# Cutting a layernorm tile into four stages and issuing them between matmul groups

## The chip, the cores and the metric

The kernel runs as one program on all 8 cores of one Trainium2 chip. Each core computes two of the 16 sequences and nothing is exchanged between cores. The metric is the device time of the slowest core in microseconds.

## What is computed

A sequence is 2048 tokens of width 1024. Four residual steps are applied, each on a layernorm of the current activations:

```
def _layernorm(x, axis=-1, eps=1e-5):
    m = jnp.mean(x, axis=axis, keepdims=True)
    v = jnp.var(x, axis=axis, keepdims=True)
    return (x - m) / jnp.sqrt(v + eps)
...
    x = x + _L0_attn_a_ref(_layernorm(x, axis=-1), L0_attn_a_w_qkv, L0_attn_a_w_proj, L0_attn_a_b_proj)
    x = x + _L0_ffn_ref(_layernorm(x, axis=-1), L0_ffn_w_gate, L0_ffn_w_up, L0_ffn_w_down)
    x = x + _L0_attn_b_ref(_layernorm(x, axis=-1), L0_attn_b_proj_qk_w, L0_attn_b_proj_qk_b, L0_attn_b_proj_v_w, L0_attn_b_proj_v_b, L0_attn_b_in_proj_w, L0_attn_b_in_proj_b, L0_attn_b_out_proj_w, L0_attn_b_out_proj_b)
    x = x + _L0_ffn_ref(_layernorm(x, axis=-1), L0_ffn_w_gate, L0_ffn_w_up, L0_ffn_w_down)
```

Attention A is a full softmax over 2048 keys of width 1024. Attention B works in segments of 4 tokens with 8 heads of 128. The feed-forward part has a hidden width of 3072.

## The kernel before

The activations lie in SBUF with features on the partitions: XF (float32) and XN (bf16, normalized), each as 8 chunks of 128 features by 2048 tokens. Work goes in tiles of 512 tokens, so one operand tile is 128x512 and one layernorm tile has 8 of them. AR is a large bf16 area for weights and intermediates, WB holds streamed weights, PS is the whole PSUM as 8 banks.

There is no scheduler. A recording layer (`Sched`, L35) takes the instructions in the order in which the Python code calls it and appends each to the list of its engine. Every engine then runs its own list in order. Dependencies are waits on counters: TensorE, VectorE and ScalarE count their finished steps in "t", "v" and "s", and a wait is always "counter at least n". So the place at which a helper is called fixes both the place of its instructions in each engine's list and, where it reads the current count, what it waits for.

A layernorm tile (`ln_tile`, L233 to L294) is one chain through three engines:

- VectorE casts 8 chunks of XF to bf16 (L237). TensorE sums them over the partitions with a column of ones, 8 matmuls into bank 6 (L241, recorded at L96). ScalarE scales the row of means (L244). TensorE spreads it over the partitions with one matmul (L247, also L96).
- VectorE subtracts it from 8 chunks (L253), ScalarE squares each (L264), TensorE sums the squares, 8 matmuls into bank 7 (L270). The subtractions wait for this count:

```
            bcm1 = ("t", sch.cnt["t"])
```

- ScalarE takes Ln (L276) and Exp (L280) of the row of variances, TensorE spreads the result (L283, recorded at L96), VectorE copies it to SBUF (L286).
- VectorE multiplies 8 chunks by it (L290).

**Start of attention A** (L381 to L415). In the first sequence three waves of matmuls (`emit_mwave`, L329) compute a weight product from wqk: 48, 48 and 32 matmuls, evacuated by VectorE (L351). Layernorm tile 0 stands between the first two waves and tile 1 between the last two. Then POOL writes the product to DRAM (L395) and loads the weights wvT for the value projection (L405). The rest is tile 2, `emit_vproj(0)`, tile 3, `emit_vproj(1)` to `(3)`. One `emit_vproj` is 8 groups of 8 matmuls in banks 0 to 5, each evacuated by ScalarE (L374). In the second sequence the waves are absent (the product is read back) and tiles 0, 1 and 2 follow each other directly. After the last `emit_vproj` comes the projection with the product (L457).

**Attention B** (L892 to L1061). The four tiles of 512 tokens are processed in two phases: phase 1 of tile b is its layernorm and 24 units of 8 matmuls (q, k and v projections: `proj_unit`, `vtm_unit`), phase 2 is 5 units of scores and softmax (`b_scores`, `b_tail`) and 8 units of output projection. `weave` (L1045) mixes phase 1 of tile b with phase 2 of tile b-1 in proportion to the lengths of their lists:

```
                tgt = (i2 + 1) * n1 // n2
                while i1 < tgt:
                    l1[i1]()
                    i1 += 1
                l2[i2]()
```

Tiles 1, 2 and 3 are woven in this way in each sequence, six times in all. `b_scores` is 8 small matmuls (L915) and an Exp on ScalarE (L929). `b_tail` is a mask on VectorE (L939), 8 matmuls with ones (L947), Ln (L958), Exp (L965), two spreading matmuls (L969, recorded at L96), a multiplication (L975), 8 matmuls with v (L984) and a copy (L1002).

The feed-forward layers call `ln_tile` too, between their first units (L632 to L644).

Of the kernel before, what the change touches and what calls it, by code (L numbers as in the profile page):

```python
# [11 lines left out]
ALU = mybir.AluOpType  # L12
# [4 lines left out]
CH = 8  # L17
# [117 lines left out]
def build(taps=None):  # L135
# [23 lines left out]
    with ExitStack() as ctx:  # L159
# [72 lines left out]

        def ln_tile(src_t0, dst_fn, dst_keys_fn):  # L233
            casts = []
            for c in range(CH):
                m = ev(sch, "vector",
                       (lambda _c=c: (lambda e: e.tensor_copy(  # L237
                           dst_fn(_c), xf(_c, src_t0, TT))))(),
                       wkeys=dst_keys_fn(c), rkeys=xfkeys(c, src_t0, TT), inc="v")
                casts.append(m)  # L240
            mm_group(sch, [(bank(6, 0, 1), ones_col, dst_fn(c)) for c in range(CH)],  # L241
                     banks=[6], waits=[casts[-1], sch.rd["cbf"]])
            s1m = ("t", sch.cnt["t"])
            mubf = ev(sch, "scalar", lambda e: e.activation(  # L244
                ROW[0:1, 0:512], bank(6, 0, 1), AF.Copy, scale=1.0 / 1024.0),
                rbanks=[6], wkeys=[("row", 0)], waits=[s1m], inc="s")
            mm_group(sch, [(bank(6), ones_row, ROW[0:1, 0:512])], banks=[6],  # L247
                     reads=[("row", 0)], waits=[mubf])
            bcm1 = ("t", sch.cnt["t"])
            tmarks = []  # L250
            for c in range(CH):
                m = ev(sch, "vector",
                       (lambda _c=c: (lambda e: e.scalar_tensor_tensor(  # L253
                           dst_fn(_c), xf(_c, src_t0, TT), 1.0, bank(6),
                           ALU.bypass, ALU.subtract)))(),
                       rbanks=[6], rkeys=xfkeys(c, src_t0, TT), waits=[bcm1], inc="v")
                for k in dst_keys_fn(c):
                    sch.wrote(k, m)
                tmarks.append(m)
            for c in range(CH):  # L260
                sqk = ("sq", c % 2)
                sqh = SQ[:, 512 * (c % 2):512 * (c % 2) + 512]
                sqm = ev(sch, "scalar",
                         (lambda _c=c, _h=sqh: (lambda e: e.activation(  # L264
                             _h, dst_fn(_c), AF.Square)))(),
                         wkeys=[sqk], waits=[tmarks[c]], inc="s")
                w = [sqm] + (sch.wqw(("ps", 7)) if c == 0 else [])
                mm = sch.op("tensor",
                            (lambda _h=sqh, _st=(c == 0), _sp=(c == CH - 1):
                             (lambda e: e.matmul(bank(7, 0, 1), ones_col, _h,  # L270
                                                 start=_st, stop=_sp)))(),
                            waits=w, inc="t")
                sch.read(sqk, mm)
            s2m = ("t", sch.cnt["t"])
            sch.wrote(("ps", 7), s2m)
            lnv = ev(sch, "scalar", lambda e: e.activation(  # L276
                ROWF[0:1, :], bank(7, 0, 1), AF.Ln, scale=1.0 / 1024.0,
                bias=MISC[0:1, MC_EPS:MC_EPS + 1]),
                rbanks=[7], wkeys=[("rowf",)], waits=[s2m, sch.rd["misc"]], inc="s")
            rr = ev(sch, "scalar", lambda e: e.activation(  # L280
                ROW[0:1, 512:1024], ROWF[0:1, :], AF.Exp, scale=-0.5),
                rkeys=[("rowf",)], wkeys=[("row", 1)], waits=[lnv], inc="s")
            mm_group(sch, [(bank(7), ones_row, ROW[0:1, 512:1024])], banks=[7],  # L283
                     reads=[("row", 1)], waits=[rr])
            bcm2 = ("t", sch.cnt["t"])
            rsb = ev(sch, "vector", lambda e: e.tensor_copy(SQ[:, 0:512], bank(7)),  # L286
                     rbanks=[7], wkeys=[("sq", 0)], waits=[bcm2], inc="v")
            for c in range(CH):
                t2 = ev(sch, "vector",
                        (lambda _c=c: (lambda e: e.tensor_tensor(  # L290
                            dst_fn(_c), dst_fn(_c), SQ[:, 0:512], ALU.mult)))(),
                        rkeys=[("sq", 0)], waits=[rsb], inc="v")
                for k in dst_keys_fn(c):
                    sch.wrote(k, t2)  # L294
# [17 lines left out]
        for s_i in range(NSEQ):  # L312
# [43 lines left out]
            def emit_ln1(g):  # L356
                ln_tile(TT * g,
                        (lambda _g=g: (lambda c: xn(c, TT * _g, TT)))(),
                        (lambda _g=g: (lambda c: xnslot(S * c + TT * _g, TT)))())

            def emit_vproj(tg):
                grp = [(tt, h2) for tt in range(4) for h2 in range(2)]
                for wave in (grp[:6], grp[6:]):
                    for gi, (tt, h2) in enumerate(wave):
# [49 lines left out]
            for tg in range(1, NG):  # L414
                emit_vproj(tg)  # L415
# [783 lines left out]
```

How the kernel before makes its waits and increments, by code:

```python
        def emit(e, _fn=fn, _w=tuple(w), _inc=inc, _n=n):  # L60
            for sname, v in _w:
                e.wait_ge(sems[sname], v)
            instr = _fn(e) if _fn is not None else None
            if _inc is not None:
                instr.then_inc(sems[_inc], _n)
```

## Time and profile before

| what | us |
|---|---|
| median of 3 runs | 4804.82 |
| the three runs | 4780.22, 5324.36, 4804.82 |
| the profiled execution | 4800.02 |
| its span on the slowest core (core 4), first to last instruction | 4798.5 |
| spans of the eight cores | 4736.6 to 4798.5 |
| busy on that core: TensorE, ScalarE, VectorE, POOL | 3993.1, 1006.0, 898.5, 181.7 |

All times of the trace are microseconds from the start of that span, on core 4. The first sequence runs from 0 to about 2490, the second from there to the end. The profile names an instruction by engine, line, operation and operands; PE is TensorE's matmul, PEld its weight load, DVE VectorE, ACT ScalarE, POOL GpSimd. Many matmuls are recorded at L96, the line of the helper `mm_group`, and are told apart by their operands: "PS<-XN,CBF" are the sums of a layernorm, "PS<-ROW,CBF" its two spreading matmuls, "PS<-AR,XN" the value projection in attention A.

### The profile page before, as it was taken

How to read it: one execution, taken by the hardware profiler on the slowest of the kernel's cores; microseconds unless marked ns; L12 is line 12 of the kernel's file. 1: busy time of each engine (PE TensorE's matmuls, PEld its weight loads, DVE VectorE, ACT ScalarE, POOL GpSimd, SP SyncE). 2: the span in 40 equal slices, each digit the busy share in tenths (PEclk: the TensorE clock that was granted, in tenths of full speed). 3: DMA queues.
4: the chain of work that ended last, by engine and by line, in shares of the span. 5: the costliest groups of instructions: out<-in, count | busy, mean ns of one | idle time of the engine just before them, and what ended most of it. 6: DMA issues, size and time to landing. Idle time of an engine off the chain costs nothing.

```text
span 4798.5 us, 48680 instructions; the slowest of 8 cores (4736.6 to 4798.5 us)
## 1 busy us (share of the span) xinstructions
PE 3993.1 (83%) x17728; PEld 1679.8 (35%) x17728; DVE 898.5 (19%) x1568; ACT 1006.0 (21%) x1504; POOL 181.7 (4%) x346
## 2 busy tenths in 40 slices
PE   4799977999587776699975999859999677759999
PEld 1333322444233332244431334314444233314444
DVE  2200022211011222312113000132111222231211
ACT  1331112110033332211003321131100333231100
POOL 0000000000000000000000000000000000000000
PEclk7888987999788887699986889969999787769999
DMA  4200011222710000022352001102222100003233
GB/s 106 44 1 6 13 18 22 40 36 36 122 54 0 1 0 9 14 38 37 64 114 69 1 1 18 18 6 39 40 36 64 38 1 1 9 1 44 38 55 84
DMA packets 67443, 160.56 MB, mean 33 GB/s; under 512 B 7056, under 2 KB 7184, under 8 KB 65552
## 3 DMA queue, kind: packets, MB, share of 16 engines
q0 software_dynamic: 49248, 123.82, 16.0%
q1 hardware_dynamic: 17968, 33.63, 2.3%
q8 instruction: 153, 2.51, 0.2%
q14 instruction: 74, 0.61, 0.0%
HBM read 239.26 MB, written 25.19 MB: 55 GB/s over the span
## 4 chain that ended last, share of the span: by engine, by line
PE 80%; ACT 7%; DVE 5%; DMA 4%; issue 3%; ACTq 0%; DVEq 0%; POOL 0%; POOLq 0%; SPq 0%
PE PS L96 55%; PE PS L676 14%; PE PS L513 5%; PE PS L554 2%; PE PS L270 2%; ACT SQ L264 2%; DMA AR<-wb 1%; DVE XN L237 1%; DVE XN L290 1%; DMA AR<-wqk 1%; DVE WB L975 1%; ACT WB L965 1%; ACT PS L958 1%; PE PS L984 1%; ACT WB L929 1%
## 5 line engine op out<-in xcount | busy, mean ns | idle before, releaser
L96 PE MATMUL PS<-XN,WB 128*128 128x512 bf16 x6144 | 1363.3, 385 | 65.0 <-DVE XN L290 62.2
L96 PEld LDWEIGHTS PS<-XN,WB 128*128 128x128 bf16 x6144 | 607.1, 99 | 821.5 <-issue 121.9
L676 PE MATMUL PS<-AR,WB 128*128 128x512 bf16 x3072 | 663.7, 379 | 4.5 <-DVE AR L625 4.5
L625 DVE SCALAR_TENSOR_TENSOR AR<-PS,SQ 128x512 bf16<-128x512 f32 x384 | 265.5, 691 | 1118.3 <-PE PS L96 1071.0
L619 ACT ACTIVATE SQ<-PS 128x512 bf16<-128x512 f32 x384 | 229.3, 597 | 1046.3 <-PE PS L96 1046.1
L96 PE MATMUL PS<-AR,XN 128*128 128x512 bf16 x1792 | 441.8, 400 | 7.9 <-DMA AR<-wvT 5.9
L676 PEld LDWEIGHTS PS<-AR,WB 128*128 128x128 bf16 x3072 | 300.3, 98 | 367.9 <-issue 6.3
L96 PE MATMUL PS<-AR 128*128 128x512 bf16 x1408 | 353.7, 412 | 14.4 <-DVE AR L290 11.7
L96 PE MATMUL PS<-XN,AR 128*128 128x512 bf16 x1280 | 327.6, 419 | 13.6 <-DVE XN L290 13.6
L513 PE MATMUL PS<-AR 128*128 128x512 bf16 x1024 | 255.7, 396 | 19.6 <-DVE MISC L524 15.6
L96 PEld LDWEIGHTS PS<-AR,XN 128*128 128x128 bf16 x1792 | 170.5, 101 | 241.5 <-issue 106.1
L96 PE MATMUL PS<-XN,CBF 128*1 128x512 bf16 x224 | 93.2, 591 | 162.7 <-DVE XN L237 162.7
L270 PE MATMUL PS<-SQ,CBF 128*1 128x512 bf16 x256 | 146.2, 577 | 91.4 <-ACT SQ L264 88.2
L96 PEld LDWEIGHTS PS<-AR 128*128 128x128 bf16 x1408 | 147.0, 105 | 205.9 <-issue 67.3
L96 PEld LDWEIGHTS PS<-XN,AR 128*128 128x128 bf16 x1280 | 134.8, 106 | 195.9 <-issue 95.1
L693 DVE SCALAR_TENSOR_TENSOR XF<-PS,XF 128x512 f32<-128x512 f32 x128 | 79.4, 682 | 595.6 <-PE PS L676 595.6
L96 PE MATMUL PS<-ROW,CBF 1*128 1x512 bf16 x192 | 87.1, 454 | 113.0 <-ACT ROW L280 81.6
L244 ACT ACTIVATE ROW<-PS 1x512 bf16<-1x512 f32 x32 | 18.8, 587 | 723.2 <-PE PS L96 723.2
L253 DVE SCALAR_TENSOR_TENSOR XN<-XF,PS 128x512 bf16<-128x512 f32 x224 | 136.3, 679 | 168.1 <-PE PS L96 168.1
L264 ACT ACTIVATE SQ<-XN 128x512 bf16<-128x512 bf16 x224 | 136.6, 629 | 73.0 <-DVE XN L253 51.3
L591 POOL DMA_DIRECT2D WB<-wg x96 | 50.7, 528 | 2377.4 <-PE PS L96 1460.7
L484 ACT ACTIVATE AR<-PS 128x512 bf16<-128x512 f32 x128 | 76.4, 597 | 277.4 <-PE PS L96 277.4
(93 smaller groups left out, 1812.6 us busy)
## 6 DMA issues: line engine op xcount, KB each, us to landing
WB<-wg POOLq DMA_DIRECT2D x96, 256.0 KB, 3.8
WB<-wu POOLq DMA_DIRECT2D x96, 256.0 KB, 4.7
WB<-wdc POOLq DMA_DIRECT2D x96, 256.0 KB, 5.9
XF<-x SPq DMA_DIRECT2D x8, 2048.0 KB, 18.4
y<-XF SPq DMA_DIRECT2D x64, 256.0 KB, 4.7
AR<-wb POOLq DMA_DIRECT2D x5, 2048.0 KB, 31.6
WB<-wpc POOLq DMA_DIRECT2D x32, 256.0 KB, 3.8
fw<-AR POOLq DMA_DIRECT2D x1, 6144.0 KB, 19.8
```

The lines of the kernel that those rows point to most:

```text
L96: (lambda e: e.matmul(_o, _l, _r, start=_st, stop=_sp)))(),
L253: (lambda _c=c: (lambda e: e.scalar_tensor_tensor(dst_fn(_c), xf(_c, src_t0, TT), 1.0, bank(6), ALU.bypass, ALU.subtract)))(),
L264: (lambda _c=c, _h=sqh: (lambda e: e.activation(_h, dst_fn(_c), AF.Square)))(),
L270: (lambda e: e.matmul(bank(7, 0, 1), ones_col, _h, start=_st, stop=_sp)))(),
L484: (lambda _kt=kt, _b=b: (lambda e: e.activation(ar(PT_B + 512 * _kt, 512), bank(_b), AF.Exp, scale=A_SCALE)))(),
L513: (lambda e: e.matmul(_o, _l, _r, start=_st, stop=_sp)))(),
L554: (lambda e: e.matmul(PS[:, 512 * (_ob + _ih):512 * (_ob + _ih) + 512], wbs(_sl, 128 * _rc, 128), ar(O_B + 1024 * _rc + 512 * _ih, 512), s ...
L591: (lambda _c=c, _sl=slot: (lambda e: e.dma_start(out=wbs(_sl), in_=d_wg[_c])))(),
L619: (lambda _bg=bg, _h=sqh: (lambda e: e.activation(_h, bank(_bg), AF.Silu, scale=DEQ)))(),
L625: (lambda e: e.scalar_tensor_tensor(ar(S * _c + TT * _g, TT), bank(_bu), DEQ, _h, ALU.mult, ALU.mult)))(),
L676: (lambda e: e.matmul(bank(_b), wbs(_sl, 128 * (_c % 8), 128), ar(S * _c + TT * _g, TT), start=(_c == 0), stop=(_c == HHC - 1))))(),
L693: (lambda _ec=ec, _g=g, _b=bb + g: (lambda e: e.scalar_tensor_tensor(xf(_ec, TT * _g, TT), bank(_b), DEQ, xf(_ec, TT * _g, TT), ALU.mult, ...
```

## The change

`ln_tile` becomes `ln_stages`, which returns four functions, a to d, with the four parts of the list above. The instructions and their operands are the same. `ln_tile` now calls the four in turn, so the feed-forward layers are as before. `emit_vproj` is called by halves, each 4 groups of 8 matmuls in banks 0 to 3. Two places use the stages apart: the start of attention A, where they are called between waves and between halves of the value projection, and attention B, where the four stages are four entries of the phase 1 list, so that its length goes from 25 to 28.

```diff
+        def ln_stages(src_t0, dst_fn, dst_keys_fn):
+            st = {}
+
+            def stage_a():
...
+                mm_group(sch, [(bank(6), ones_row, ROW[0:1, 0:512])], banks=[6],
+                         reads=[("row", 0)], waits=[mubf])
+
+            def stage_b():
+                bcm1 = ("t", sch.cnt["t"])
...
+                st["s2m"] = ("t", sch.cnt["t"])
+                sch.wrote(("ps", 7), st["s2m"])
+
+            def stage_c():
+                lnv = ev(sch, "scalar", lambda e: e.activation(
...
+                st["rsb"] = ev(sch, "vector",
+                               lambda e: e.tensor_copy(SQ[:, 0:512], bank(7)),
+                               rbanks=[7], wkeys=[("sq", 0)], waits=[bcm2], inc="v")
+
+            def stage_d():
...
+            return [stage_a, stage_b, stage_c, stage_d]
+
         def ln_tile(src_t0, dst_fn, dst_keys_fn):
...
+            for f in ln_stages(src_t0, dst_fn, dst_keys_fn):
+                f()
...
-            def emit_vproj(tg):
+            def emit_vproj(tg, half):
                 grp = [(tt, h2) for tt in range(4) for h2 in range(2)]
-                for wave in (grp[:6], grp[6:]):
...
+                wave = grp[:4] if half == 0 else grp[4:]
...
                 emit_mwave(waves[0])
-                emit_ln1(0)
+                LT[0][0]()
                 emit_mwave(waves[1])
-                emit_ln1(1)
+                LT[0][1]()
                 emit_mwave(waves[2])
+                LT[0][2]()
+                LT[0][3]()
                 dma(sch, "gpsimd",
...
-                emit_ln1(0)
-                emit_ln1(1)
+                for f in LT[0]:
+                    f()
...
-            emit_ln1(2)
-            emit_vproj(0)
-            emit_ln1(3)
+            LT[1][0]()
+            LT[1][1]()
+            emit_vproj(0, 0)
+            LT[1][2]()
+            LT[1][3]()
+            LT[2][0]()
+            emit_vproj(0, 1)
+            LT[2][1]()
+            emit_vproj(1, 0)
+            LT[2][2]()
+            LT[2][3]()
+            LT[3][0]()
+            emit_vproj(1, 1)
+            LT[3][1]()
+            emit_vproj(2, 0)
+            LT[3][2]()
+            LT[3][3]()
+            emit_vproj(2, 1)
+            emit_vproj(3, 0)
+            emit_vproj(3, 1)
...
             def build_ph1(b):
-                units = [lambda b=b: ln_tile(
+                units = list(ln_stages(
                     TT * b, (lambda c: breg(b, "xnb", 512 * c, 512)),
-                    (lambda c: bkeys(b, "xnb", 512 * c, 512)))]
+                    (lambda c: bkeys(b, "xnb", 512 * c, 512))))
```

What that does to the lists of the engines is seen at three places. The first is TensorE's list at the start of attention A in the first sequence, after the third wave of matmuls. Before ("XN,CBF" sums of a layernorm, "ROW,CBF" a spreading matmul, "SQ,CBF" sums of squares, "AR,XN" value projection):

```order
L337 MATMUL PS<-AR 128x512 x32
L96 MATMUL PS<-XN,CBF 1x512 x8
L96 MATMUL PS<-ROW,CBF 128x512
L270 MATMUL PS<-SQ,CBF 1x512 x8
L96 MATMUL PS<-ROW,CBF 128x512
L96 MATMUL PS<-AR,XN 128x512 x64
L96 MATMUL PS<-XN,CBF 1x512 x8
L96 MATMUL PS<-ROW,CBF 128x512
L270 MATMUL PS<-SQ,CBF 1x512 x8
L96 MATMUL PS<-ROW,CBF 128x512
L96 MATMUL PS<-AR,XN 128x512 x192
```

The same list after the change, from the third wave to the projection of the second half of tile 1 (the lines of the file have shifted: L356 was L337, L277 was L270):

```order
L356 MATMUL PS<-AR 128x512 x32
L96 MATMUL PS<-ROW,CBF 128x512
L96 MATMUL PS<-XN,CBF 1x512 x8
L96 MATMUL PS<-ROW,CBF 128x512
L277 MATMUL PS<-SQ,CBF 1x512 x8
L96 MATMUL PS<-AR,XN 128x512 x32
L96 MATMUL PS<-ROW,CBF 128x512
L96 MATMUL PS<-XN,CBF 1x512 x8
L96 MATMUL PS<-ROW,CBF 128x512
L96 MATMUL PS<-AR,XN 128x512 x32
L277 MATMUL PS<-SQ,CBF 1x512 x8
L96 MATMUL PS<-AR,XN 128x512 x32
```

The bursts of 64 and 192 projection matmuls have become five of 32 and one of 96, and tile 1, which stood between the second and third waves, has moved behind the third.

The second place is ScalarE's list in the same stretch, after the change (L393 evacuates the projection, L271 squares, L285 is Ln, L290 Exp, L248 the row of means):

```order
L248 ACTIVATE ROW<-PS 1x512
L271 ACTIVATE SQ<-XN 128x512 x8
L393 ACTIVATE AR<-PS 128x512 x4
L285 ACTIVATE ROWF<-PS,MISC 1x512
L290 ACTIVATE ROW<-ROWF 1x512
L248 ACTIVATE ROW<-PS 1x512
L393 ACTIVATE AR<-PS 128x512 x4
L271 ACTIVATE SQ<-XN 128x512 x8
L393 ACTIVATE AR<-PS 128x512 x4
L285 ACTIVATE ROWF<-PS,MISC 1x512
L290 ACTIVATE ROW<-ROWF 1x512
```

Before, Ln and Exp stood directly behind the 8 squares of their tile. Now the 4 evacuations of a half projection stand between the squares and Ln, and in tiles 2 and 3 another 4 stand ahead of the squares.

The third place is TensorE's list in attention B, where phase 1 of tile 1 is woven with phase 2 of tile 0, before (L915 scores, L947 the ones of the softmax, L984 with v, "AR" alone the q projection):

```order
L270 MATMUL PS<-SQ,CBF 1x512 x8
L96 MATMUL PS<-ROW,CBF 128x512
L915 MATMUL PS<-XN 128x128 x8
L96 MATMUL PS<-AR 128x512 x16
L915 MATMUL PS<-XN 128x128 x8
L947 MATMUL PS<-WB,CBF 1x128 x8
L96 MATMUL PS<-WB,CBF 128x512 x2
L984 MATMUL PS<-WB,XN 128x128 x8
L96 MATMUL PS<-AR 128x512 x16
```

and after (L950 was L915, L982 was L947, L1019 was L984):

```order
L277 MATMUL PS<-SQ,CBF 1x512 x8
L950 MATMUL PS<-XN 128x128 x8
L96 MATMUL PS<-ROW,CBF 128x512
L950 MATMUL PS<-XN 128x128 x8
L982 MATMUL PS<-WB,CBF 1x128 x8
L96 MATMUL PS<-WB,CBF 128x512 x2
L1019 MATMUL PS<-WB,XN 128x128 x8
L96 MATMUL PS<-AR 128x512 x16
```

The first scores have moved ahead of the spreading matmul, and the first pair of q units (16 matmuls), which stood between the first and the second scores, has moved behind the first tail.

## Rows read from the trace of the kernel before

**Rows 1.** The page, chain that ended last, share of the span by engine.

```profile
PE 80%; ACT 7%; DVE 5%; DMA 4%; issue 3%; ACTq 0%; DVEq 0%; POOL 0%; POOLq 0%; SPq 0%
```

**Rows 2.** Windows: start:end, length, busy of PE, PEld, DVE, ACT, POOL, clock, DMA.

```profile
76.80:80.00 3.20, 3.20 (x9) 1.16 (x9) 2.86 (x8) 0.00 (x0) 0.00 (x0) 0.51 0.02 5
80.00:88.80 8.80, 8.80 (x41) 3.80 (x39) 0.61 (x2) 0.00 (x0) 0.00 (x0) 1.00 0.00 0
2536.00:2595.00 59.00, 28.09 (x54) 5.11 (x54) 26.90 (x58) 21.70 (x34) 0.00 (x0) 0.50 0.28 74
2630.00:2668.00 38.00, 37.88 (x177) 17.04 (x175) 0.00 (x0) 13.13 (x22) 0.00 (x0) 1.00 0.00 0
```

**Rows 3.** Timeline, tile 1 in sequence 2: start, us, engine, line, operation, [idle before].

```profile
2559.00 3.57 PE L96 MATMUL PS<-XN,CBF 128*1 128x512 bf16 x8 [6.57 <-DVE XN L237]
...
2563.51 0.58 PE L96 MATMUL PS<-ROW,CBF 1*128 1x512 bf16 x1 [0.93 <-ACT ROW L244]
2564.19 4.87 DVE L253 SCALAR_TENSOR_TENSOR XN<-XF,PS 128x512 bf16<-128x512 f32 x8 [5.34 <-PE PS L96]
2571.56 0.68 ACT L276 ACTIVATE ROWF<-PS,MISC 1x512 f32<-1x512 f32 x1 [0.83 <-PE PS L270]
...
2573.21 0.58 PE L96 MATMUL PS<-ROW,CBF 1*128 1x512 bf16 x1 [1.75 <-ACT ROW L280]
...
2574.76 2.77 DVE L290 TENSOR_TENSOR XN<-XN,SQ 128x512 bf16<-128x512 bf16 x8
...
2580.36 3.57 PE L96 MATMUL PS<-XN,CBF 128*1 128x512 bf16 x8 [6.57 <-DVE XN L237]
```

**Rows 4.** Timeline, start of attention A in sequence 1.

```profile
53.44 4.47 DVE L351 CAST AR<-PS 128x512 bf16<-128x512 f32 x6 [50.10 <-PE PS L337]
...
66.52 0.58 PE L96 MATMUL PS<-ROW,CBF 1*128 1x512 bf16 x1 [2.22 <-ACT ROW L244]
...
76.80 12.06 PE L337 MATMUL PS<-AR 128*128 128x512 bf16 x48
...
93.75 2.76 DVE L237 CAST XN<-XF 128x512 bf16<-128x512 f32 x8
...
111.19 8.48 PE L337 MATMUL PS<-AR 128*128 128x512 bf16 x32
...
122.76 2.82 DVE L237 CAST XN<-XF 128x512 bf16<-128x512 f32 x8
...
124.00 0.68 POOL L406 DMA_DIRECT2D AR<-wvT  x1
...
146.38 16.54 PE L96 MATMUL PS<-AR,XN 128*128 128x512 bf16 x64 [5.85 <-DMA AR<-wvT]
...
163.06 0.60 ACT L374 ACTIVATE AR<-PS 128x512 bf16<-128x512 f32 x1 [1.13 <-PE PS L96]
...
175.46 43.58 PE L96 MATMUL PS<-AR,XN 128*128 128x512 bf16 x192
```

**Rows 5.** Timeline, value projection in sequence 2 and the burst behind it.

```profile
2595.08 15.88 PE L96 MATMUL PS<-AR,XN 128*128 128x512 bf16 x64
...
2610.89 1.89 PE L96 MATMUL PS<-XN,CBF 128*1 128x512 bf16 x8
...
2623.72 44.82 PE L96 MATMUL PS<-AR,XN 128*128 128x512 bf16 x192
```

**Rows 6.** Timeline, attention B: first woven tile, and (last row) the second.

```profile
1493.26 1.03 PE L915 MATMUL PS<-XN 128*128 128x128 bf16 x8
1494.44 1.11 ACT L929 ACTIVATE WB<-PS,MISC 128x1024 bf16<-128x1024 f32 x1 [1.95 <-PE PS L915]
1496.98 1.22 DVE L939 SCALAR_TENSOR_TENSOR WB<-WB,CBF 128x1024 bf16<-128x1024 bf16 x1
1497.21 4.91 PE L96 MATMUL PS<-AR 128*128 128x512 bf16 x16 [2.92 <-DVE AR L290]
...
1504.32 0.61 PE L947 MATMUL PS<-WB,CBF 128*1 128x128 bf16 x8 [1.75 <-ACT WB L929]
...
1613.78 6.34 PE L96 MATMUL PS<-XN,AR 128*128 128x512 bf16 x16 [2.92 <-DVE XN L290]
```

More of the change, by code:

```diff
@@ L231, in build @@
         sch.rd["bv2"] = bv2m
-        def ln_tile(src_t0, dst_fn, dst_keys_fn):
[L234 to L294, printed above, removed]
@@ new lines, in build @@
+            LT = {g: ln_stages(TT * g,
+                               (lambda _g=g: (lambda c: xn(c, TT * _g, TT)))(),
+                               (lambda _g=g: (lambda c: xnslot(S * c + TT * _g, TT)))())
+                  for g in range(NG)}
+            def emit_vproj(tg, half):
+                grp = [(tt, h2) for tt in range(4) for h2 in range(2)]
+                wave = grp[:4] if half == 0 else grp[4:]
+                for gi, (tt, h2) in enumerate(wave):
+                    b = gi
+                    rds = [k for kk in range(CH) for k in xnslot(S * kk + TT * tg, TT)]
+                    rds += arslot(WVT_B, 8192)
+                    gm = mm_group(sch,
+                                  [(bank(b), xn(k, TT * tg + 128 * tt, 128),
+                                    ar(WVT_B + 1024 * k + 512 * h2, 512))
+                                   for k in range(CH)],
+                                  banks=[b], reads=rds, waits=[wvld])
+                    ev(sch, "scalar",
+                       (lambda _tg=tg, _tt=tt, _h2=h2, _b=b: (lambda e: e.activation(
+                           ar(V_B + 1024 * (4 * _tg + _tt) + 512 * _h2, 512),
+                           bank(_b), AF.Copy)))(),
+                       rbanks=[b],
+                       wkeys=arslot(V_B + 1024 * (4 * tg + tt) + 512 * h2, 512),
+                       waits=[gm], inc="s")
@@ L408, in build @@
                        wkeys=arslot(WVT_B, 8192))
-            emit_ln1(2)
-            emit_vproj(0)
-            emit_ln1(3)
+            LT[1][0]()
[18 more added lines that the diff above has]
+            emit_vproj(3, 1)
             if s_i == 0:
                 tap("xn1", XN[:, :])
-            for tg in range(1, NG):
-                emit_vproj(tg)
-            if s_i == 0:
                 tap("v", AR[:, V_B:V_B + 16384])
```

76 lines of the change are left out of this document (56 added, 20 removed).

## The prediction

> **What bounds the kernel now.** I read the chain of waits first. TensorE holds 80% of the chain that ended last [rows 1], so a change matters where it lengthens or shortens TensorE's idle stretches. Next came the windows: in the dense stretches TensorE runs back to back at its full clock (177 matmuls in 38.00 us, 0.215 us each, granted clock 1.00), while through three layernorm tiles in a row the granted clock is 0.50, the lower of its two levels, 1.2 GHz [rows 2]. A layernorm tile therefore costs twice: TensorE waits for VectorE and ScalarE, and what it runs next starts slowly. Last came the timeline, for the links of one tile [rows 3]:
>
> - sums of a tile to its first spreading matmul: 2559.00 to 2563.51, 4.5 us;
> - from there to the subtractions 0.7, and from these to Ln 2564.19 to 2571.56, which is 7.4, or 7.25 to the end of the last matmul of squares, since Ln starts some 0.15 behind it;
> - Ln to the second spreading matmul: 1.65 us;
> - from that to the sums of the next tile (copy, 8 multiplications, 8 casts on VectorE): 2573.21 to 2580.36, 7.15 us.
>
> A spreading matmul is over and the next burst begins 0.5 us after its start.
>
> **What the order allows.** Each engine runs its list in order, so a projection burst covers a stage only if the stage's work on VectorE or ScalarE is neither behind the burst's evacuations nor made to wait for it. Of the four stages little passes. Stage a must finish on TensorE before the burst behind it. Stage b reads the count of "t" where it is called: in tiles 2 and 3 that is after a burst of 32, so the subtractions wait for that burst, though their data were ready before it. In stage c Ln stands behind the 4 evacuations of the burst ahead. Only stage d and the next tile's casts need no burst, and in the new order they stand directly ahead of the sums that wait for them.
>
> **Start of attention A, second sequence.** Up to the end of tile 1's squares, at 2571.4 (Ln at 2571.56 [rows 3]), nothing changes. From there:
>
> - A burst of 32 takes 32 x 0.215 = 6.9 us and its slow start. The bursts of 48, 32, 64, 192 and 192 [rows 4, 5] took 1.7, 1.6, 2.8, 2.3 and 3.5 us more than at 0.215 each; I take 2.3. In the first of them the clock was 0.51 for 3.2 us, then 1.00 [rows 2]. So 9.2 us behind squares. Behind stage a, where 3.6 us of sums have just run, I take 1.3, between nothing and 2.3: 8.2 us.
> - Behind a burst the last evacuation starts 0.15 us later and takes 0.60 [rows 4], then comes Ln: 0.8 + 1.65 = 2.45 us to the spreading matmul. Then 7.15 to the next sums, 4.5 to the next spreading matmul, 0.5. With the burst: 9.2 + 2.45 + 7.15 + 4.5 + 0.5 = 23.8 us.
> - The burst behind stage a with stage b after it: 8.2 + 0.1 + 7.25 = 15.5 us.
>
> Both occur twice (tiles 2 and 3): 78.6. Then the burst (2,0), 2.45 and 0.5: 12.15. Then 96 matmuls, 20.6 + 2.3 = 22.9. The sum is 113.7 us, which ends at 2685.1. Before, the projection ended at 2623.72 + 44.82, about 2668.4 after the overlap with the next group [rows 5]. **+16.7 us.** By parts: 7.15 of multiplications and casts between tiles 2 and 3 that lay beside `emit_vproj(0)` (the sums at 2610.89 followed without a wait [rows 5]), 3 x 0.65 for Ln behind an evacuation, 6.2 for four more slow starts (66.9 us in six bursts against 60.7 in two), and 1.7 for sums at the lower clock (3.57 against 1.89). What the 7.15 now bares has nothing beside it.
>
> **The same, first sequence.** Stage a of tile 0 is as before, its spreading matmul at 66.52, so wave 2 runs from 67.0 to 79.1 (12.06 us). VectorE's 6 evacuations come first (casts began 4.9 us after the wave's end, 93.75 against 88.9 [rows 4]), so the subtractions start at 84.0 and wave 3 at 91.2. It takes 8.48, to 99.7. Ln and Exp did run beside wave 3: this is the one place where a stage is covered, 2.2 us. Then 4 evacuations (122.76 against 119.7: 3.1 us) hold up the copy to 102.8; multiplications and casts of tile 1 take it to the sums at 109.2; 4.5 + 0.7 + 7.25 end its squares at 121.6. The weights wvT are late: POOL waits for the multiplications, till 106.4, issues the DRAM write and then wvT at 107.0. Before it was issued at 124.00 and matmuls began 22.3 us later [rows 4], so now at 129.4. TensorE waits 7.8 us for it, 1.9 more than before. Plus 113.7: 243.1 against 219.0 before (175.46 + 43.58, less the overlap, 218.9). **+24.2 us.** The excess over the second sequence is tile 1, which stood between two waves and now adds to the serial part what the waves used to hide of casts and multiplications, and wvT.
>
> **Attention B, six woven tiles.** Before [rows 6]: squares end at 1491.0, scores at 1493.26, then TensorE waits 2.92 us for the multiplications, 16 q matmuls from 1497.21, second scores, ones at 1504.32: 13.3 us. After: scores at once, 1.0; Exp 0.15 + 1.11; Ln behind it on ScalarE, 0.1 + 1.65 to the spreading matmul; 0.76 copy and 0.8 to the first multiplication, 2.7 for eight; the mask behind them 1.2 + 0.15; that is 9.6 us to the ones. The 16 q matmuls now follow the tail: 4.9, so 14.5 against 13.3. In the second tile they took 6.34 before [rows 6] and would take nearer 5.5 after, which turns +1.2 into +0.4. I take **+1.0 each, +6 in all**. Bounds: -2 each, if the slow q pairs fall from 6.34 to 16 x 0.215 = 3.4; +2.5 each, if they stay at 6.34 (9.6 + 6.34 against 13.3).
>
> **At no cost**: feed-forward (the same calls in turn), the first tile of attention B (nothing woven), banks 0 to 3 in place of 0 to 5 (ScalarE needs 0.60 of each 1.72 us group; if that cover went, each group would wait under 0.8 us, some 25 us over 32 groups a sequence).
>
> **The sum.** 16.7 + 24.2 + 6 = 46.9 on the profiled execution's 4800.0: **4847 us**. That execution lies 0.1% under the median of the runs, so no correction is made. The rise is 1.0%; a measurement of this kernel can tell some 2% from no change.
>
> **A rule weighed.** The Trainium skill, Perfetto Trace Analysis, Optimization Strategy, says that where the busiest engine changes between regimes, performance may be improved by interleaving them. The trace does show two regimes [rows 2]. By the rule the value projection would cover the stages beside it and the time would be that of the second rival.
>
> **Rivals.**
>
> - *The woven part gains*: the two chains in attention B overlap more than I count, -3 us for each of six instead of +1. For: TensorE's 2.92 us wait goes. Against: the mask then waits for the same multiplications. 4847 - 24 = 4823.
> - *The projection covers the stages* (not slower): in each sequence two stages b (7.25 each) and three stages c (2.45 each) lie beside bursts, 21.9 us: 4847 - 44 = 4803, no change. Against: the count that b waits for and ScalarE's order. It decides if subtractions start within a burst.
> - *The clock stays down* (slower): bursts of 32 could end before the clock rises, since the 16 matmuls at 1613.78 took 6.34 us, nearly all at the lower level [rows 6]. All 256 matmuls of a sequence at twice 0.215 cost 55 us a sequence, less the 12 of slow starts counted (4 x 2.3 + 2 x 1.3): 4847 + 2 x 43 = 4933. It decides where a burst of 32 takes over 12 us. Against: the clock rose 3.2 us into a burst [rows 2].
>
> **How the numbers follow.** The forecast's case 0.80, the woven gain 0.08, the cover 0.07, the clock 0.05. Bounds inside the forecast: nothing for the eight additional bursts or 3.5 for all twelve (-16, +18), attention B -18 or +9, scatter of a run 10 either way. Not all fall together: 4812 to 4882, which holds the woven gain and leaves out the cover and the clock. Over 2% slower (above 4901) takes the clock case; nothing reaches 2% faster but an unseen effect, 0.01.
>
> **What would show it.** Right: in tiles 2 and 3 VectorE's subtractions start within 0.2 us after a burst of 32 ends; Ln starts right behind an evacuation; PE waits about 6.6 us for L240 before the sums of tiles 1 to 3; five bursts of 32 of 8 to 10 us; the projection with the product starting at about 243 in the first sequence and 17 us later than before, counted from the first sums, in the second; TensorE waiting some 8 us for wvT; ones 9.6 us behind the squares in woven tiles. Wrong: subtractions inside a burst, or a burst of 32 above 12 us, or a total outside the range with feed-forward windows changed, since nothing there should move.

## The result and the profile after

The changed kernel takes 4822.42 us (median of its runs) against 4804.82. Its time is 1.0058 of the time before, 95% interval 1.003 to 1.0086, so it is slower by 0.3 to 0.9%, within the 2% of "no change". The forecast was 4847, range 4812 to 4882. A repetition in another comparison (e9 below) gave 1.0038, interval 1.002 to 1.0057. The ratios leave out runs in which one half of the chip, or both, ran at a lower granted clock, which happens with every kernel here and also in e8's profile; the medians contain them. Single profiles differ by up to 24 us in attention A of each sequence for a reason that is not the change (last section), so below I compare medians of the eight cores, or cores without such a stretch.

The page of the profile after, its share of the chain by engine, answers to [rows 1]: VectorE and the DMAs have gained a point each, TensorE has lost one.

```profile
PE 79%; ACT 7%; DVE 6%; DMA 5%; issue 3%; ACTq 0%; DVEq 0%; POOL 0%; POOLq 0%; SPq 0%
```

Where the time went can be read only by stage. This table is worked out from the records of all cores in each profile: medians of the eight, in us, between ScalarE instructions that both kernels have (rows of means, evacuations). "Start" is the span's start (sequence 1) or the first row of means (sequence 2) to the first evacuation of the projection with the product; "woven" is the three woven tiles. The last two columns are the fastest run of the kernel and the fastest run of the kernel before in the same comparison.

```
                         start     start     woven    woven    fastest  fastest
                         seq 1     seq 2     seq 1    seq 2    run      before
before                   221.6     129.4     414.4    413.5
changed                  247.4     142.8     407.9    409.0    4797.76   4777.18
e9 changed again         239.7     143.1     407.9    407.9    4779.46   4756.14
e1 start only            242.9     140.9     414.7    413.8    4789.21   4758.24
e2 woven part only       221.7     129.5     407.9    409.1    4749.61   4758.24
e3 whole tile, pair moved 222.1    129.3     404.3    403.8    4740.90   4758.24
e4 scores ahead alone    222.2     129.4     418.0    417.7    4765.05   4758.24
e5 count read at stage a 238.7     140.7     408.1    408.9    4776.77   4757.33
e6 Ln ahead of the burst 235.2     131.7     408.0    408.0    4765.67   4757.33
e7 casts ahead           192.4     120.3     414.4    412.5    4714.36   4757.33
e10 best                 190.1     121.0     404.1    403.9    4703.17   4756.14
```

Differences given in the text are medians of the eight cores' own differences from before. For the first start they count from its first row of means, where nothing else is said. So the changed kernel has +24.8, +13.1, -6.2 and -4.2.

Both starts of attention A lengthened, and both woven parts became shorter, which I had not forecast. The feed-forward layers changed by 2.2 us or less. The first start scatters: +24.8 here, +17.2 in e9 and +21.3 in e1, which have the same instructions there.

**Second sequence.** These are the rows of the timeline after (core 4) that answer to [rows 3, 5]:

```profile
2574.99 3.57 PE L96 MATMUL PS<-XN,CBF 128*1 128x512 bf16 x8 [6.57 <-DVE XN L240]
...
2587.38 8.49 PE L96 MATMUL PS<-AR,XN 128*128 128x512 bf16 x32
...
2596.02 0.60 ACT L393 ACTIVATE AR<-PS 128x512 bf16<-128x512 f32 x1 [1.13 <-PE PS L96]
2596.52 0.66 ACT L285 ACTIVATE ROWF<-PS,MISC 1x512 f32<-1x512 f32 x1
...
2598.16 0.37 PE L96 MATMUL PS<-ROW,CBF 1*128 1x512 bf16 x1 [2.28 <-ACT ROW L290]
...
2599.50 2.77 DVE L303 TENSOR_TENSOR XN<-XN,SQ 128x512 bf16<-128x512 bf16 x8
2602.19 2.76 DVE L240 CAST XN<-XF 128x512 bf16<-128x512 f32 x8
...
2605.10 3.57 PE L96 MATMUL PS<-XN,CBF 128*1 128x512 bf16 x8 [6.57 <-DVE XN L240]
...
2610.12 9.06 PE L96 MATMUL PS<-AR,XN 128*128 128x512 bf16 x32
...
2619.28 4.87 DVE L259 SCALAR_TENSOR_TENSOR XN<-XF,PS 128x512 bf16<-128x512 f32 x8 [14.33 <-PE PS L96]
...
2625.86 8.03 PE L96 MATMUL PS<-AR,XN 128*128 128x512 bf16 x32
```

Read them as one cycle. The burst at 2587.38 is over at 2595.9. Ln starts at 2596.52, right behind the last evacuation, though its data were ready 9 us before. Then TensorE waits 2.28 us for Exp and 6.57 us for multiplications and casts. The next burst runs from 2610.12 to 2619.18, and the subtractions start 0.1 us after it, having idled 14.33 us. Nothing of this cycle's chain lies beside a burst.

**First sequence**, the same view, answers to [rows 4]:

```profile
103.10 0.68 DVE L297 CAST SQ<-PS 128x512 bf16<-128x512 f32 x1
...
107.28 2.17 POOL L417 DMA_DIRECT2D fm<-AR  x1 [72.17 <-DVE XN L240]
109.45 0.54 POOL L427 DMA_DIRECT2D AR<-wvT  x1
...
109.48 3.21 PE L96 MATMUL PS<-XN,CBF 128*1 128x512 bf16 x8 [9.16 <-DVE XN L240]
...
132.70 8.72 PE L96 MATMUL PS<-AR,XN 128*128 128x512 bf16 x32 [11.11 <-DMA AR<-wvT]
```

The copy is at 103.10 (forecast 102.8) and the sums at 109.48 (109.2). The wait for wvT is 11.11 us instead of 7.8.

**Attention B**, second woven tile, TensorE's timeline, before and then after. First before, rows around the last one of [rows 6]:

```profile
1606.98 0.59 PE L270 MATMUL PS<-SQ,CBF 128*1 128x512 bf16 x1 [0.22 <-ACT SQ L264]
...
1628.27 5.95 PE L96 MATMUL PS<-XN,AR 128*128 128x512 bf16 x16
...
1656.72 5.38 PE L96 MATMUL PS<-XN,AR 128*128 128x512 bf16 x16
...
1672.74 1.89 PE L96 MATMUL PS<-AR 128*128 128x512 bf16 x8
1674.47 3.62 PE L96 MATMUL PS<-XN,AR 128*128 128x512 bf16 x16
...
1715.75 3.57 PE L96 MATMUL PS<-AR,CBF 128*1 128x512 bf16 x8 [4.85 <-DVE AR L237]
```

After:

```profile
1625.63 0.58 PE L277 MATMUL PS<-SQ,CBF 128*1 128x512 bf16 x1 [0.22 <-ACT SQ L271]
...
1635.53 1.01 PE L982 MATMUL PS<-WB,CBF 128*1 128x128 bf16 x8 [4.06 <-DVE WB L974]
...
1642.33 4.83 PE L96 MATMUL PS<-XN,AR 128*128 128x512 bf16 x16
...
1669.58 4.86 PE L96 MATMUL PS<-XN,AR 128*128 128x512 bf16 x16
...
1684.82 1.89 PE L96 MATMUL PS<-AR 128*128 128x512 bf16 x8
1686.54 5.34 PE L96 MATMUL PS<-XN,AR 128*128 128x512 bf16 x24
...
1731.27 3.57 PE L96 MATMUL PS<-AR,CBF 128*1 128x512 bf16 x8 [4.85 <-DVE AR L240]
```

From the last squares to the sums of the next tile it was 108.8 us and is 105.6, 3.1 less. It comes apart at three marks. Up to the first burst that follows a tail: 21.3 before, 16.7 after, since before a q pair of 6.34 us stood ahead of it (-4.6). From there to the first output projection (the "x8" row): 44.5 and 42.5, the pairs between the tails take 4.6 to 5.0 instead of 4.8 to 6.0 (-2.0). In the dense end: 43.0 and 46.4, since the displaced pair is done there, in two groups of 24 in place of 16 matmuls, at 1.72 us each (+3.4). A pair that took 6.34 us now takes 3.4.

### The profile page after: what moved, and what is told of

It is laid out like the page before. It is cut to its first block, busy times and chain, and to the rows that moved or that the text cites. A ratio compares the mean times of both kernels' runs of the same rounds, so it can differ in the third digit from the quotient of the medians.

```text
span 4821.9 us, 48683 instructions; the slowest of 8 cores (4764.8 to 4821.9 us)
## 1 busy us (share of the span) xinstructions
PE 3983.7 (83%) x17728; PEld 1680.6 (35%) x17728; DVE 898.2 (19%) x1568; ACT 1005.2 (21%) x1504; POOL 183.1 (4%) x346
## 4 chain that ended last, share of the span: by engine, by line
PE 79%; ACT 7%; DVE 6%; DMA 5%; issue 3%; ACTq 0%; DVEq 0%; POOL 0%; POOLq 0%; SPq 0%
PE PS L96 55%; PE PS L711 13%; PE PS L548 5%; PE PS L589 2%; ACT SQ L271 2%; PE PS L277 2%; DVE XN L303 1%; DMA AR<-wb 1%; DVE XN L240 1%; DMA AR<-wqk 1%; DVE WB L1010 1%; ACT WB L1000 1%; ACT PS L993 1%; PE PS L1019 1%; ACT WB L964 1%
## 5 line engine op out<-in xcount | busy, mean ns | idle before, releaser
L96 PE MATMUL PS<-AR,XN 128*128 128x512 bf16 x1792 | 447.2, 403 | 12.9 <-DMA AR<-wvT 11.1
L96 PE MATMUL PS<-AR 128*128 128x512 bf16 x1408 | 347.5, 407 | 2.7 <-ACT AR L1037 2.7
L548 PE MATMUL PS<-AR 128*128 128x512 bf16 x1024 | 249.3, 389 | 19.6 <-DVE MISC L559 15.6
L277 PE MATMUL PS<-SQ,CBF 128*1 128x512 bf16 x256 | 142.5, 563 | 97.9 <-ACT SQ L271 94.3
L248 ACT ACTIVATE ROW<-PS 1x512 bf16<-1x512 f32 x32 | 18.8, 587 | 729.9 <-PE PS L96 729.9
L271 ACT ACTIVATE SQ<-XN 128x512 bf16<-128x512 bf16 x224 | 136.1, 629 | 81.4 <-DVE XN L259 60.8
```

The costliest lines, as they stand in the source:

```text
L96: (lambda e: e.matmul(_o, _l, _r, start=_st, stop=_sp)))(),
L271: (lambda _c=c, _h=sqh: (lambda e: e.activation(_h, dst_fn(_c), AF.Square)))(),
L277: (lambda e: e.matmul(bank(7, 0, 1), ones_col, _h, start=_st, stop=_sp)))(),
L548: (lambda e: e.matmul(_o, _l, _r, start=_st, stop=_sp)))(),
```

## The experiments

**e1 and e2: one half of the change each.** e1 keeps the new start of attention A and calls `ln_tile` as one entry in attention B, as before. e2 does the opposite.

```diff
 e1:
             def build_ph1(b):
-                units = list(ln_stages(
+                units = [lambda b=b: ln_tile(
...
 e2:
-                LT[0][0]()
+                emit_ln1(0)
                 emit_mwave(waves[1])
-                LT[0][1]()
+                emit_ln1(1)
```

> Only the start of attention A is changed, the weave of attention B is as before. Stages are measured from the first row of means (ACT, mubf) to the first evacuation of the projection with the product: before 156 us in the first sequence and 129.4 in the second (medians of the eight cores), with the whole change 24.8 and 13.1 more. Theory (the two parts are independent, the start of attention A costs 33 to 38 us, the weave gives 10 back): these two stages +20 to +25 and +13, woven part 0, total 4815 to 4845 against 4780 to 4805 of before. Rival (the loss at the start of A comes with the changed clock history of the rest, or the gain of the weave depends on it): the stages differ from the whole change by more than 3 us outside the clock episodes.

> Only the weave of attention B is changed, the start of attention A is as before. Theory: the woven part (first row of means of the first woven tile to that of the next feed-forward layer, 414 us before) falls by 6.2 in the first sequence and 4.2 in the second as in the whole change, 10 us in all, and nothing else moves: 0.2% faster, 4768 to 4795. Rival (the prediction's +1 us for each woven tile, the shortening being an accident of the clock in that run): the woven part is 414 +/- 3 in both.

e1's fastest run is 31 us above the fastest one before, and its starts are +21.3 and +11.6, its woven part +0.4 and +0.2. e2 is 0.9981 of before (0.997 to 0.9992), its woven part -6.4 and -3.8 us, its starts unchanged. So the two halves have opposite signs, and my +6 for attention B has the wrong one. They add up as far as the scatter of the first start allows: +32.9 and -10.2 is +22.7, between the whole change's +19.5 in e9 and +27.5 in its first profile.

**e3 and e4: the two parts of the woven change apart.** Both have the start as before. In the woven part the change moves the first scores ahead of stage c, and it moves the q pairs behind the tails. e3 moves only the pair: all four stages come ahead of the first scores. e4 keeps the pairs where they were and moves only the scores.

```diff
 e3:
                     tgt = (i2 + 1) * n1 // n2
+                    if i2 == 0:
+                        tgt = 4 if n1 else 0
 e4:
                     tgt = (i2 + 1) * n1 // n2
+                    if n1 and i2 > 0:
+                        tgt = (i2 + 1) * (n1 - 3) // n2 + 3
```

> Start of attention A as before; in the weave the layernorm tile is issued whole ahead of the first scores, as before, but the first pair of q units keeps the late place that it has in the changed kernel. Theory (the gain comes from the pair, which leaves a stretch where 16 matmuls take 4.9 to 6.3 us for one where they take 3.5 and leaves ScalarE and VectorE waits to lie on each other; putting the first scores and their Exp ahead of Ln costs 2 us): squares end to the first ones of the softmax 7.5 us against 9.4 in the changed kernel and 13.3 before; woven part 18 to 24 us shorter than before over both sequences. Rival (the gain comes from the early scores): the woven part gains nothing, 0 +/- 3, or loses.

> Start of attention A as before; in the weave the first scores go ahead of Ln as in the changed kernel, but the first pair of q units stays between the first and second scores as before. Theory: the multiplications end 2.1 us later, and the pair and all behind it with them: squares end to the first ones 15.5 us against 13.3, woven parts 12 us longer in all, 4785 to 4815. Rival (early scores are the gain): woven parts 5 to 12 us shorter.

e3 is 0.9963 of before (0.9945 to 0.998), its woven parts -10.1 and -9.2 us. e4 is 1.0016 (1.0003 to 1.0029), its woven parts +3.6 and +4.9. Again they add up: -10.1 + 3.6 is -6.5 where e2 has -6.4, and -9.2 + 4.9 is -4.3 where it has -3.8. The gain is the pairs' place, and the scores in front of Ln cost something, 8.5 us over both sequences where I had expected 12. The ones came 7.3 to 7.5 us after the squares in e3 and 15.4 to 17.0 in e4 (expected 7.5 and 15.5). By tile, from the end of the squares to the end of the tile (median of the cores, first sequence):

```
            tile 1   tile 2   tile 3
before      111.1    112.5    104.2
changed     108.4    109.4    103.3
e3          108.2    109.4    100.2
e4          111.6    112.8    106.8
```

The scores cost 2.6 to 3.1 us in the third tile (e4 less before, the change less e3) and at most 0.5 in the other two. Why it is the third one I did not trace. Tile 1 took 108.7 on three of the eight cores before as well, core 4 among them, so the gain there is a median's: on core 4 it is 0.3 us.

**e5: the first lock.** The count that the subtractions wait for is stored at the end of stage a.

```diff
                          reads=[("row", 0)], waits=[mubf])
+                st["bcm1"] = ("t", sch.cnt["t"])
 
             def stage_b():
-                bcm1 = ("t", sch.cnt["t"])
+                bcm1 = st["bcm1"]
```

> The changed kernel with one edit: the count that stage b's subtractions wait for is read at the end of stage a and not at the start of stage b, so in tiles 2 and 3 they no longer wait for the burst of 32 between the two. Theory (ScalarE's order binds behind it: the squares stand behind the 4 evacuations of the burst, whose last ends 0.75 us after it, and the first square came 0.8 us after it anyhow): the subtractions start inside the burst, TensorE's squares end at most 0.5 us earlier, the start of attention A is 0 to 2 us shorter in each sequence than with the whole change. Rival (the count binds alone): the 5 us of subtractions are covered, 3 to 5 us less for each of two tiles, 6 to 10 us per sequence.

The timeline of e5, second sequence, core 5:

```profile
2588.20 8.90 PE L96 MATMUL PS<-AR,XN 128*128 128x512 bf16 x32
2588.38 4.87 DVE L260 SCALAR_TENSOR_TENSOR XN<-XF,PS 128x512 bf16<-128x512 f32 x8 [5.34 <-PE PS L96]
...
2597.26 0.60 ACT L394 ACTIVATE AR<-PS 128x512 bf16<-128x512 f32 x1 [1.13 <-PE PS L96]
2597.75 1.14 ACT L272 ACTIVATE SQ<-XN 128x512 bf16<-128x512 bf16 x2
...
2603.46 8.11 PE L96 MATMUL PS<-AR,XN 128*128 128x512 bf16 x32
```

The subtractions now lie within the burst, 4.87 us covered. From the burst's end to the next burst it is 6.4 us in both tiles, where the changed kernel (core 4) has 6.7 and 6.9: the gain is 0.3 and 0.5 us, because the squares stand behind the burst's evacuations on ScalarE. Over the start it is +10.9 in place of +13.1; most of what is left of that is in the last burst (96 matmuls in 20.89 us, 22.58 in the changed kernel). That part can't be put down to the edit: e1, whose start is the changed kernel's, has 20.89 too on five of its eight cores in this sequence, and is at +11.6. Taking the wait away opens one of two locks. It also answers the second rival's condition, "it decides if subtractions start within a burst": they do here, and the cover is still not there.

**e6: the second lock, at stage c.** Ln and Exp are called ahead of the burst, the spreading matmul and the copy behind it, for tiles 1 to 3.

```diff
             LT[1][1]()
+            LT[1][4]()
             emit_vproj(0, 0)
-            LT[1][2]()
+            LT[1][5]()
```

> The changed kernel with stage c cut in two: Ln and Exp are issued ahead of the burst of 32, the spreading matmul and the copy behind it (tiles 1 to 3, both sequences). Theory (ScalarE's order keeps Ln behind the evacuations, 2.3 us between the end of the burst and the spreading matmul): that wait goes, 3 x 2.3 us, the start of attention A 5 to 7 us shorter in each sequence than with the whole change, about 10 to 14 us in all. Rival (the wait is given back as a later wait for the VectorE chain or a slower start): under 2 us per sequence.

The timeline of e6, second sequence, core 4:

```profile
2593.12 8.23 PE L96 MATMUL PS<-AR,XN 128*128 128x512 bf16 x31
2593.28 0.68 ACT L285 ACTIVATE ROWF<-PS,MISC 1x512 f32<-1x512 f32 x1 [0.82 <-PE PS L277]
...
2601.29 0.38 PE L96 MATMUL PS<-ROW,CBF 1*128 1x512 bf16 x1
...
2608.25 3.57 PE L96 MATMUL PS<-XN,CBF 128*1 128x512 bf16 x8 [6.58 <-DVE XN L240]
...
2613.06 7.08 PE L96 MATMUL PS<-AR,XN 128*128 128x512 bf16 x32
```

Ln starts inside the burst and the spreading matmul follows it with no wait. The start of the second sequence is 131.7, only 1.9 above before and 11 under the changed kernel. The removed waits are 2.28, 2.56 and 2.28, in sum 7.1. Of the other 4, the last burst gives 1.4 to 1.7 (20.89 us on all eight cores, where the changed kernel has 22.2 to 22.6). The rest is in how long the bursts of 32 took, and that differs by core: behind stage a they ran in 7.08 us on core 4, 0.22 a matmul, but in 8.56 and 8.97 on core 6 of the same profile. In the first sequence the same three waits are gone, and the start, +14.2, is 3.0 us under e9's and 7.1 under e1's. So the waits are removed as expected, but what a start gains by it lay between 3 and 11 us, where I had expected 5 to 7 in each sequence.

**e7: what the order does cover.** Tiles are whole again, and the woven part is as before. The casts of the next tile stand ahead of a burst. The three waits between tiles 0 to 3 in the second sequence have 32, 32 and 64 projection matmuls beside them, and wvT is loaded right behind the weights wqk.

```diff
+            def cast(g):
+                LT[g][4]()
+            def rest(g):
+                for k in (5, 1, 2, 3):
+                    LT[g][k]()
...
+                cast(0)
                 emit_mwave(waves[0])
+                rest(0)
+                cast(1)
                 emit_mwave(waves[1])
+                rest(1)
+                cast(2)
                 emit_mwave(waves[2])
...
+                rest(0)
+                cast(1)
+                emit_vproj(0, 0)
+                rest(1)
+                cast(2)
+                emit_vproj(0, 1)
```

> Weave as before. At the start of attention A every layernorm tile is issued whole again from its sums on, but its casts stand ahead of the burst in front of it, the half projections (0,0) and (0,1) stand between tiles 0, 1 and 2 in the second sequence, and wvT is loaded right behind wqk. Theory (what the change bared is the copy, multiplications and casts, 7.15 us ahead of each sums, and what it could not cover is the rest of the chain): against before, start of A in the first sequence including the time to the first row of means 25 to 32 us shorter (9 + 9 + 8 for three tiles that no longer wait for evacuations and casts, 6 for wvT), in the second 9 to 13 shorter; 4715 to 4760. Rival (bursts pay their slow start again and VectorE, now fuller ahead of the subtractions, delays them): less than half of it.

It is 0.991 of before (0.9882 to 0.9939), with -29.4 us at the first start (6.9 of it ahead of the first row of means) and -9.2 at the second. The timeline of e7, second sequence, core 4:

```profile
2525.95 8.39 PE L96 MATMUL PS<-AR,XN 128*128 128x512 bf16 x31
2526.19 0.69 DVE L300 CAST SQ<-PS 128x512 bf16<-128x512 f32 x1 [4.91 <-PE PS L96]
2526.99 2.77 DVE L306 TENSOR_TENSOR XN<-XN,SQ 128x512 bf16<-128x512 bf16 x8
...
2529.68 2.77 DVE L240 CAST XN<-XF 128x512 bf16<-128x512 f32 x8
...
2534.27 1.89 PE L96 MATMUL PS<-XN,CBF 128*1 128x512 bf16 x8
```

Compare this with the changed kernel's row at 2605.10. The multiplications and casts (7.15 us in my sum) lie beside the burst, and the sums follow it with no wait, at 1.89 us instead of 3.57. It works with bursts of 32 as well, because VectorE has no evacuations in this stretch and its work is called ahead of the burst. That is the stage which the change left bare.

**e8 and e10: the best version, twice.** e7, with e3's weave, and with all of tile 0 ahead of the first wave in the first sequence. The diff shows the last part, against e7.

```diff
                 cast(0)
-                emit_mwave(waves[0])
                 rest(0)
+                emit_mwave(waves[0])
```

> The start of attention A as in the previous kernel, but with layernorm tile 0 of the first sequence issued ahead of the first wave of matmuls, which waits for wqk anyway, and the weave with the layernorm tile whole and the first q pair late. Theory (the parts add): the first 220 us are another 8 to 14 us shorter, the woven parts 19 us shorter than before as measured for that weave alone; 1.2 to 1.7% faster than before, 4685 to 4730. Rival (x arrives too late for tile 0 ahead of the wave, which then starts later than 53 us by as much as was won): no gain over the previous kernel at the start, 1.0 to 1.2% in all.

> The previous best kernel once more, since its one profile had a disturbed die. Its undisturbed die showed spans of 4695.5 to 4698.7, against 4747.7 to 4778.8 for the same cores of before. Theory (the parts add): all cores near 4697, median of the undisturbed runs 4695 to 4705, 1.2 to 1.4% faster than before. Rival (tile 0 ahead of the first wave costs what it wins on other cores): 4710 to 4720 as in the kernel with the casts ahead alone.

e10 is 0.9877 of before (0.9847 to 0.9907), median 4706.51 us: faster than both kernels, though by less than 2%: by 1.2% and, by its fastest run and e9's of the same comparison, 1.6%. (e8's fastest run took 4728.05; in its profile cores 0 to 3 had spans of 4695.5 to 4698.7.) The two gains add up, the starts of e7 and the woven part of e3. The third part was a miss. I had expected 8 to 14 us of it in e8, and the start is 190.1 against 192.4. The timeline of e10, core 4, shows why:

```profile
33.60 2.78 DVE L240 CAST XN<-XF 128x512 bf16<-128x512 f32 x8 [30.45 <-DMA XF<-x]
...
52.39 12.77 PE L360 MATMUL PS<-AR 128*128 128x512 bf16 x47
...
65.26 4.46 DVE L374 CAST AR<-PS 128x512 bf16<-128x512 f32 x6 [9.06 <-PE PS L360]
```

The activations arrive at 33.60 and tile 0 lasts to 52.39, 18.8 us in which no wave runs. The first wave then takes 12.77 us at a stretch, and its evacuations begin at 65.26, where they began at 53.44 before [rows 4]. The second wave waits for them. The tile is moved, not hidden, and only some 2 us are left of it.

**e9: the changed kernel again**, in another comparison.

> The changed kernel itself once more. In its first profile cores 2 to 5 ran the stretch from the value projection into the scores of the first sequence at a granted clock near 0.8 and lost about 24 us there, as cores 0, 1, 4 and 5 did in the profile of before. Theory (these episodes are scatter, and the change is the sum of its stages: +20 and +12 at the two starts of attention A, -10 in the woven parts): an undisturbed profile shows those three numbers, and its time lies 20 to 24 us above an undisturbed run of before, about 4780 against 4758. Rival (the change itself brings the episode on): cores lose 24 us in attention A again, more often than before's.

Its ratio is 1.0038. No core has the slow stretch of the last section, and the stages differ from before by +17.2, +13.4, -6.5 and -4.6, in sum +19.5. That answers the rival that the change itself brings the stretch on. Its fastest run is 23.3 us above the fastest one before.

## Why the prediction was right, and where it was not

- **Start of attention A, second sequence**: +16.7 forecast, +13.1 measured (e9 +13.4). The four named signs are there: waits of 6.57 us for L240, subtractions 0.1 us after a burst, Ln right behind an evacuation, five bursts between 7.7 and 9.1 us (I had named 8 to 10). Two terms were too large. I gave the six bursts 66.9 us, and on core 4 they took 8.49, 9.06, 8.03, 8.69, 7.74 and 22.58, in sum 64.6. I had the order wrong too: 9.2 behind squares and 8.2 behind stage a, and on this core it is the bursts behind stage a that are slower. And stage b with its wait took 6.7 and 6.9, not 7.35. That is 2.3 + 1.1 = 3.4. Core 4 itself is at +12.3, 4.4 under the forecast; the remainder is spread over the other links, a few tenths each.
- **Start, first sequence**: +24.2 forecast; +17.2 in e9 and +21.3 in e1, and +24.8 in the changed kernel's profile, where four of the eight cores had the slow stretch. The stretch from the first projection matmul on, which I put at 113.7, took 107.8 on core 0 of e9 (129.53 to 237.28), so the same terms were too large here, by 5.9. "This is the one place where a stage is covered" holds: Ln ran beside wave 3. The step "issues the DRAM write and then wvT at 107.0" was 2.4 us early, since the issue of the write held POOL for 2.17 us (0.54 before), and the first matmul on the weights came 23.2 us after their issue instead of 22.3.
- **Attention B**: +6 forecast, -10.4 measured, and -11.1 in e9. The ones came 9.3 us after the last squares ended, forecast 9.6, so the chain was right. What it replaced was too short in my count: I set it against the 13.3 us of the first tile on core 4, and 42 of the 48 woven tiles of the kernel before had 14.0 to 15.0. The step that failed is "The 16 q matmuls now follow the tail: 4.9, so 14.5 against 13.3". It counts one pair as added behind the first tail. But all pairs move back by one place and the last one falls out of the row, into the dense end, where it costs 3.4 us. My bound of -2 each took the right price for it and dismissed it. The first rival, -3 for each of six, was the nearer one: -1.8 each, by another mechanism than "the two chains overlap".
- **No cost**: the feed-forward layers cost nothing that the stages show, and ScalarE's evacuations keep to the 1.72 us of a group in the dense rows. No run tries banks 0 to 3 alone.
- **The sum**: 46.9 us forecast. The ratio makes it 0.58% of 4805, 28 us; the stages of e9, without the slow stretch, 19.5. Of the 27.4 us between forecast and e9, 17.1 are attention B, 7.0 the first start and 3.3 the second. The result lies inside the range because that reached down to the woven gain. That is in part luck: the rise is about half of the one forecast, the largest part of the gap is a term of the wrong sign, and the base of 4800 came from a core that had the slow stretch in both sequences.
- **Rivals**: "the clock stays down" is refuted: in both profiles of the change no burst of 32 took over 9.5 us, and 10.3 in the slow stretch, where the sign was 12. "The projection covers the stages" is refuted for this order, and e5 shows that its stated condition was not enough. By the rule weighed (the Trainium skill, Perfetto Trace Analysis, Optimization Strategy), interleaving the regimes may help. Here the rule holds or not by the lists: the change interleaves and loses 31 us at the starts (e9), and e7 interleaves the same work in another order and gains 38.6, a part of it by loading wvT earlier and by casting tile 0 ahead of the first wave's evacuations (6.9 us lie ahead of the first row of means).

## What to carry to other kernels

In lists that run in order, a burst covers a stage only if the stage's instructions stand ahead of the burst's evacuations on their own engine, and if the count that they wait for was read before the burst: look at both, since opening one of the two for stage b gained 0.3 to 0.5 us a tile. (No run opens both for stage b.) Cut a chain where its work is on an engine without evacuations (here VectorE's multiplications and casts), and leave the other parts whole. When a list in a proportional weave grows, every entry shifts, so price the whole row and its dense end, not the first place.

## What was not expected of the hardware

**Attention A has a slow form on pairs of cores.** The stretch from the projection with the product to the end of attention A takes 420.4 us or 444.5, with a few between. Windows of the kernel before, core 4 and then core 2, columns as in [rows 2]:

```profile
300.00:350.00 50.00, 47.24 (x166) 15.38 (x165) 0.68 (x1) 14.71 (x25) 0.00 (x0) 0.77 0.00 1
```

```profile
300.00:350.00 50.00, 46.58 (x212) 17.57 (x212) 0.85 (x2) 15.22 (x25) 0.00 (x0) 0.93 0.00 1
```

The same program, at the same place: 166 matmuls at a granted clock of 0.77, 212 at 0.93, with nearly the same busy time. In the next window, 350 to 400, it is 0.81 on core 4 and 1.00 on core 2. Cores 0, 1, 4 and 5 had it in the first sequence of the profile before, cores 4 and 5 in the second as well. In the profile after it was cores 2 to 5 in the first and 4 to 7 in the second. In no other profile of the table did any core have it, the changed kernel's repetition included. It always came on both cores of a pair (0 and 1, 2 and 3, and so on). It costs up to 24 us each time. What sets it off stays open. Who compares two single profiles of this kernel can be 24 us off either way for each sequence, as much as the change itself. Whole runs show it too: the fastest of the kernel before took 4777.18 us in the first comparison and 4756 to 4758 in the three others.

**The same burst, behind the same waits, takes 7.08 or 9.06 us.** On core 4, 32 matmuls took 7.08 us in e6 and 9.06 in the changed kernel, both directly behind a tile's sums and spreading matmul. Windows of e6 (sums, then the burst) and of the changed kernel (sums, then the burst's two halves), columns as in [rows 2]:

```profile
2608.00:2612.00 4.00, 3.57 (x8) 0.88 (x8) 0.10 (x1) 0.08 (x1) 0.00 (x0) 0.50 0.00 0
2613.00:2620.10 7.10, 7.10 (x33) 3.05 (x32) 0.00 (x0) 1.79 (x3) 0.00 (x0) 1.00 0.00 0
```

```profile
2605.00:2609.50 4.50, 3.57 (x8) 0.88 (x8) 0.00 (x0) 0.59 (x1) 0.00 (x0) 0.50 0.00 0
2610.10:2615.00 4.90, 4.90 (x15) 1.86 (x15) 0.00 (x0) 0.60 (x1) 0.00 (x0) 0.59 0.02 3
2615.00:2619.20 4.20, 4.18 (x20) 1.67 (x18) 0.00 (x0) 1.19 (x2) 0.00 (x0) 1.00 0.00 0
```

In both the sums run at a granted clock of 0.50, 1.2 GHz. In e6 the whole burst has 1.00, 2.4 GHz; in the changed kernel it begins at 0.59 and gets 1.00 in its second half. It looks as if the waits that e6 removes made the difference: ahead of the sums TensorE had been idle for 6.58 us there, and for 2.28 and then 6.57 in the changed kernel. But core 6 of the changed kernel, same profile, same tile, has the same two waits and the short burst. Its timeline, and the window of its burst:

```profile
2582.59 3.19 PE L96 MATMUL PS<-XN,CBF 128*1 128x512 bf16 x8 [6.57 <-DVE XN L240]
...
2587.02 7.08 PE L96 MATMUL PS<-AR,XN 128*128 128x512 bf16 x31
```

```profile
2587.00:2594.20 7.20, 7.04 (x32) 3.05 (x32) 0.00 (x0) 1.79 (x3) 0.00 (x0) 1.00 0.01 2
```

And in e6 six of the eight cores need 8.5 to 9.0 us for their second burst. So the order of the work does not fix whether a short burst begins at 1.2 or at 2.4 GHz; what does is not shown here. I had taken one allowance of 2.3 us from bursts of all lengths. Measured over the cores, a burst of 32 took 0.2 to 2.5 us more than 32 x 0.215, and the same list on two cores differs by as much. A prediction that counts a dozen such bursts carries that scatter.
